# Order of the opening loads, place of the first tile's input and of one routing comparison in an attention and mixture-of-experts kernel

## The chip, the cores and the metric

One core of a Trainium2 chip runs the whole kernel. The metric is the device time of one execution in microseconds. A span is the time from the first to the last instruction in the profile; the execution's own time is a little longer than its span.

## What is computed

The reference takes 32 sequences of 256 positions and 256 features. Per sequence it is one attention followed by a layer with 8 experts:

```
q = x + embed[stage]                      # one bias per sequence and feature
o = softmax(q @ side.T) @ side            # side is key and value
t = rmsnorm(o) * norm_w
two of 8 experts by softmax(t @ gate.T), weights renormalised
h1 = t @ w1.T + 2 * (t @ a1[e].T) @ b1[e].T      # h3 likewise
act = silu(h1) * h3
y = sum over the two experts of weight * (act @ w2.T + 2 * (act @ a2[e].T) @ b2[e].T)
out = x + y
```

All of it is in float32. The kernel splits each matmul operand into a high and a low part and adds three products (high by high, high by low, low by high).

## The kernel before, in words

**Two stages.** Attention goes sequence by sequence, 32 steps, numbered 0 to 31. The expert stage goes in 16 tiles of 512 tokens (two sequences each), and each tile in 8 chunks. Attention writes its transposed result to a scratch tensor in device memory (`t_scratch`), and the expert stage reads it back as `t_in`.

**Every engine has its program written out by hand**, with semaphores between them. In attention step c:

- TensorE (`pe step`): scores of sequence c; transposes of q and k of sequence c+1, only for sequences up to 5 (L1404); one weight transpose job (L1397); the gate matmuls of c-2 (L1475, once per step, so a clock for the steps); attention times value of c-1 (L1351 to L1353); the transposes of the softmax (L1459); in steps 0 to 8 a second job.
- VectorE (`dve step`): row maximum of the scores (L1022), low part of k (L1006), then `beside(c - 1)`, the routing of the first four sequences cut in pieces, then the gate's read-out (L1036), the block transposes of q and k of c+2 (L988, L995), low part of the softmax (L1027).
- ScalarE: high parts, exponentials, copy of the result to `oT` (L794), which waits until the store of two sequences earlier has left the buffer.
- GpSimd (`pool step`): bias of sequence c+2 (`add_bias`, L666 for sequences up to 5, L650 for later ones), low part of q (L655), low part of value (L642).

Sequences from 6 on (`TURNED`) come in as pairs of blocks by `load_x_pair` and `load_k_pair` and are turned on VectorE; sequences 0 to 5 come in as rows by `load_xs` and `load_kv`. All these tiles are rings of four buffers.

**SyncE issues almost all transfers, in one order.** The opening list (L502 to L530) interleaves the first sequences with the weights: after `load_xs(4)` it stores the bias, loads w2 and b1, `load_kv(4)`, b3, a2 (L523), b2 in two parts (L525, 64-byte runs), waits for the stored bias and reads it back in four parts (L529). Only then does `step(1)` begin, with `load_xs(5)` (L451) ahead of `store(0)`; `load_kv(5)` (L457) stands in `step(2)` behind a pair load and ahead of `store(1)`. A weight job on TensorE uses a2 in steps 8 and 9 and b2 in step 9.

**The first tile's input.** `t_in` of tile 0 lies over the staging buffers of w1, so `load_scaled_part(0)` waits for all 20 weight jobs (the last is in step 9) and for stores 0 to 3. Two loads of 256 KB (one per sequence) and one broadcast of 256 KB (`rstd`, after the routing results were stored in step 22) are issued behind the stores of steps 23, 24 and 25. VectorE multiplies `t_in` by `rstd` in steps 28 and 29 (L1129).

**The routing of the first four sequences** runs on VectorE as small 128x64 operations: `route_copy` (copies the logits, takes their maximum, compares for equality, L1056) in VectorE's step 11, `route_hot1` (L1059 to L1061) in step 12, and so on to step 20. Later groups are routed inside the expert stage in one piece.

Of the kernel before, what the change touches and what calls it, by code (L numbers as in the profile page):

```python
# [29 lines left out]
AXIS = mybir.AxisListType  # L30

P = 128
BATCH, S, D = 32, 256, 256
# [4 lines left out]
DC = D // P  # L38
# [13 lines left out]
TURNED = range(6, BATCH)  # L52
# [3 lines left out]
def adaln_moe_ffn(nc, x, side, itok, embed, norm_w, w1, w3, w2, gate_w, a1, b1, a3, b3, a2, b2, out):  # L56
    ctx = ExitStack()
    with ctx:
        def sem(name):
            return ctx.enter_context(nc.semaphore(name))  # L60
# [4 lines left out]
        def sb(stack, name, shape, dt=F32):  # L65
            return stack.enter_context(nc.sbuf_tensor(name, shape, dt))
# [37 lines left out]
        g_logits = sb(ctx, "g_logits", [P, GCOLS, E])  # L104
        g_z = sb(ctx, "g_z", [P, GCOLS])
        g_top1 = sb(ctx, "g_top1", [P, GCOLS])
        g_top2 = sb(ctx, "g_top2", [P, GCOLS])
        g_best = sb(ctx, "g_best", [P, GCOLS])
        g_key = sb(ctx, "g_key", [P, GCOLS, E])
# [29 lines left out]
        a2_in = sb(early, "a2_in", [ER, F])  # L139
        b2_in = sb(early, "b2_in", [P, DC, E, R])  # L140
# [65 lines left out]
        a2_loaded = sem("a2_loaded")  # L206
        b2_loaded = sem("b2_loaded")
# [140 lines left out]
        ROUTE_STEP = JOB_STEPS[-1] + 1  # L348
# [16 lines left out]
        DVE_BIAS = 4  # L365
        ROWS_STEP = ROUTE_STEP + 10
        FIRST_ROWS_STEP = ROWS_STEP + 2
        SCALED_STEPS = range(FIRST_ROWS_STEP + 1, FIRST_ROWS_STEP + 4)
        MASK_STEP = BATCH - 4
        T0_STEPS = range(27, 29)  # L370

# [68 lines left out]
        def _(sp):  # L440
# [7 lines left out]
            def load_xs(c):  # L448
                if c >= RING:
                    sp.wait_ge(q_ready, c - RING + 1)  # L450
                sp.dma_start(x_in[c % RING][:, :, :], x_rows[bass.ds(SC * c, SC)].rearrange("k p d -> p k d")  # L451
                             ).then_inc(xs_loaded[c % RING], 16)

            def load_kv(c):
                if c >= RING:
                    sp.wait_ge(value_lo_ready, c - RING + 1)
                sp.dma_start(kv[c % RING][:, :, :], side_rows[bass.ds(SC * c, SC)].rearrange("k p d -> p k d")  # L457
                             ).then_inc(kv_loaded[c % RING], 16)

            def load_x_pair(c):  # L460
                if c - RING in TURNED:
                    sp.wait_ge(q_turned, turned_no(c - RING + 1))
                else:
                    sp.wait_ge(q_ready, c - RING + 2)
                for g in range(P // BLK):
                    rows = x_pair[pair_at(c)][g * BLK:(g + 1) * BLK].rearrange("p k h d -> p (k h d)")
                    sp.dma_start(rows.rearrange("p (n y) -> p n y", n=2 * BLOCKS),  # L467
                                 x_blocks[g][:, BLOCKS * c:BLOCKS * (c + 2)]).then_inc(x_pair_loaded[pair_at(c)], 16)

            def load_k_pair(c):  # L470
                if c - RING in TURNED:
                    sp.wait_ge(k_turned, turned_no(c - RING + 1))
                for g in range(P // BLK):
                    rows = k_pair[pair_at(c)][g * BLK:(g + 1) * BLK].rearrange("p k n -> p (k n)")
                    sp.dma_start(rows.rearrange("p (n y) -> p n y", n=2 * BLOCKS),
                                 side_blocks[g][:, BLOCKS * c:BLOCKS * (c + 2)]).then_inc(k_pair_loaded[pair_at(c)], 16)

            def store(c):
                sp.wait_ge(oT_copied, c + 1)
                sp.dma_start(t_scratch[bass.ds(P * c, P), :].rearrange("p (n s) -> p n s", s=P).rearrange(  # L480
                             "p (d h) s -> p d h s", d=DC), oT[c % 2][:, :, :, 0:P]
                             ).then_inc(t_stored[c % 2], 16)
# [8 lines left out]
            def step(c):  # L491
                if c % 2 == 0 and c + 4 in TURNED:
                    load_x_pair(c + 4)
                if c % 2 == 1 and c + 3 in TURNED:
                    load_k_pair(c + 3)
                if 5 <= c + 3 < BATCH:
                    load_kv(c + 3)
                if c + 4 < BATCH and c + 4 not in TURNED:
                    load_xs(c + 4)
                store(c - 1)  # L500

            load_kv(0)  # L502
# [16 lines left out]
            sp.dma_start(w2_in[:, :, :], w2.rearrange("(c p) f -> p c f", p=P)).then_inc(w2_loaded, 16)  # L519
            sp.dma_start(b1_in[:, :, :], b1.rearrange("e (p j) r -> p e (j r)", j=FC)).then_inc(b_loaded, 16)  # L520
            load_kv(4)
            sp.dma_start(b3_in[:, :, :], b3.rearrange("e (p j) r -> p e (j r)", j=FC)).then_inc(b_loaded, 16)
            sp.dma_start(a2_in[:, :], a2.rearrange("e r f -> (e r) f")).then_inc(a2_loaded, 16)  # L523
            for c in range(DC):
                sp.dma_start(b2_in[:, c], b2[:, c * P:(c + 1) * P, :].rearrange("e p r -> p e r")  # L525
                             ).then_inc(b2_loaded, 16)
            sp.wait_ge(bias_stored, 16)
            for g in range(P // BLK):
                sp.dma_start(bias_rep[g * BLK:(g + 1) * BLK], bias_scratch.rearrange("(j s) b -> s j b", s=BLK)  # L529
                             ).then_inc(bias_rep_loaded, 16)  # L530
            for c in range(1, ROWS_STEP):
                step(c)


            def load_t_seq(c, b):
                sp.dma_start(t_in[c % 2][:, b].rearrange("p c s -> p (c s)"), t_seqs[2 * c + b]
                             ).then_inc(tile_loaded[c % 2] if c else scaled_loaded, 16)
# [7 lines left out]
            def load_scale(c, w):  # L545
                row = scale_scratch[w, bass.ds(KT * c, KT)].rearrange("k n -> (k n)")
                sp.dma_start((rho, rstd)[w][c % 2][:, :], row.partition_broadcast(P)
                             ).then_inc(tile_loaded[c % 2] if c or w == 0 else scaled_loaded, 16)
# [12 lines left out]
            def load_scaled_part(k):  # L561
                if k == 0:
                    sp.wait_ge(wT_ready, JOBS)
                    for p in range(2):
                        sp.wait_ge(t_stored[p], 32)
                if k == 2:
                    sp.wait_ge(rows_stored, 32)
                    load_scale(0, 1)
                else:
                    load_t_seq(0, k)  # L570
# [19 lines left out]
                sp.wait_ge(out_stored[c % 2], out_count(c))  # L590


            for c in range(ROWS_STEP, BATCH):
                step(c)
                if c == FIRST_ROWS_STEP:
                    store_rows(0)
                if c in SCALED_STEPS:
                    load_scaled_part(c - SCALED_STEPS[0])
                if c == MASK_STEP:
                    load_masks(0)  # L600
                    load_scale(0, 0)
# [347 lines left out]
        def _(dve):  # L949
# [94 lines left out]
            def link(r, k, ins):  # L1044

                ins.then_inc(route_chain, 1)
                dve.wait_ge(route_chain, ROUTE_OPS * r + k)

            def bcast(ap):
                return ap.unsqueeze(2).to_broadcast([P, GCOLS, E])  # L1050
# [3 lines left out]
            def pick_best(r, k, best):  # L1054
                link(r, k, nc.vector.tensor_reduce(best[:, :], g_logits[:, :, :], AXIS.X, ALU.max))
                link(r, k + 1, nc.vector.tensor_tensor(g_key[:, :, :], g_logits[:, :, :], bcast(best[:, :]), ALU.is_equal))  # L1056

            def pick_hot(r, k, hot):
                link(r, k, nc.vector.tensor_tensor(g_key[:, :, :], g_key[:, :, :], rank, ALU.mult))  # L1059
                link(r, k + 1, nc.vector.tensor_reduce(g_best[:, :], g_key[:, :, :], AXIS.X, ALU.max))  # L1060
                link(r, k + 2, nc.vector.tensor_tensor(hot[:, :, :], g_key[:, :, :], bcast(g_best[:, :]), ALU.is_equal))  # L1061

            def route_copy(r):
                cols = bass.ds(GCOLS * r, GCOLS)
                dve.wait_ge(gate_read, GROUP * r + GROUP)
                link(r, 1, nc.vector.tensor_scalar(g_logits[:, :, :], logits[:, cols, :], 1.0, None, ALU.mult))
                nc.vector.scalar_tensor_tensor(g_eps[:, :], row_sum[:, cols], EPS, row_sum[:, cols], ALU.mult, ALU.mult
                                               ).then_inc(eps_ready, 1)
                dve.wait_ge(eps_ready, r + 1)
                link(r, 2, nc.vector.tensor_tensor(g_z[:, :], mean_sq[:, cols], g_eps[:, :], ALU.add))  # L1070
                pick_best(r, 3, g_top1)

            def route_hot1(r):
                pick_hot(r, 5, g_hot1)

            def route_rest(r):
# [13 lines left out]
            def route_first(r):  # L1090
                route_copy(r)
                route_hot1(r)
# [592 lines left out]
```

## Time and profile before

| | us |
|---|---|
| three runs, median (lowest to highest) | 1292.85 (1291.66 to 1294.93) |
| the profiled execution's own time | 1292.7 |
| its span | 1290.9 |
| TensorE busy in the span | 1280.8 (99%) |
| VectorE, ScalarE, GpSimd busy | 858.6, 531.7, 262.3 |
| mean granted TensorE clock | 0.999 |

Attention fills about the first 165 us, the expert stage the rest. The span is compared with the profiled execution's own time; 1.8 us lie outside it. That execution stands 0.15 us under the median of the three runs.

### The profile page before, as it was taken

How to read it: one execution, taken by the hardware profiler on the slowest of the kernel's cores; microseconds unless marked ns; L12 is line 12 of the kernel's file. 1: busy time of each engine (PE TensorE's matmuls, PEld its weight loads, DVE VectorE, ACT ScalarE, POOL GpSimd, SP SyncE). 2: the span in 40 equal slices, each digit the busy share in tenths (PEclk: the TensorE clock that was granted, in tenths of full speed). 3: DMA queues.
4: the chain of work that ended last, by engine and by line, in shares of the span. 5: the costliest groups of instructions: out<-in, count | busy, mean ns of one | idle time of the engine just before them, and what ended most of it. 6: DMA issues, size and time to landing. Idle time of an engine off the chain costs nothing.

```text
span 1290.9 us, 18409 instructions
## 1 busy us (share of the span) xinstructions
PE 1280.8 (99%) x7078; PEld 1116.5 (86%) x7078; DVE 858.6 (67%) x1584; ACT 531.7 (41%) x991; POOL 262.3 (20%) x213
## 2 busy tenths in 40 slices
PE   9999999999999999999999999999999999999998
PEld 8999988888888888888888888888888888888887
DVE  6899856656675676657665676566665766565656
ACT  6878843333433334333332343333433343233332
POOL 2778720202020201102020202020110202020200
PEclk9999999999999999999999999999999999999999
DMA  8889830100102020202010010202020201002000
GB/s 276 226 229 235 222 90 1 59 17 22 53 2 74 1 74 3 74 1 67 8 43 33 14 61 2 74 1 74 2 74 1 74 1 48 28 9 66 1 17 17
DMA packets 121248, 76.55 MB, mean 59 GB/s; under 512 B 63162, under 2 KB 112200, under 8 KB 121032
## 3 DMA queue, kind: packets, MB, share of 16 engines
q1 hardware_dynamic: 120848, 75.35, 20.8%
q8 instruction: 56, 0.92, 0.3%
q14 instruction: 32, 0.26, 0.1%
q10 hardware_dynamic: 312, 0.02, 0.0%
HBM read 58.21 MB, written 17.14 MB: 58 GB/s over the span
## 4 chain that ended last, share of the span: by engine, by line
PE 95%; DVE 2%; SPq 1%; DMA 1%; POOL 0%; ACT 0%; issue 0%; DVEq 0%; POOLq 0%
PE bank L1352 30%; PE bank L1351 30%; PE bank L1353 30%; PE bank L1475 2%; PE bank L1459 1%; DMA x_pair<-in_x 0%; PE bank L1397 0%; SPq L467 0%; PE bank L1363 0%; DVE neg_max L1022 0%; SPq L529 0%; DVE q L988 0%; DMA kv<-in_fside_BxSxS 0%; SPq L457 0%; SPq L523 0%; DVE kT_lo L1006 0%
## 5 line engine op out<-in xcount | busy, mean ns | idle before, releaser
L1223 DVE TENSOR_TENSOR act_a<-silu_a,bank 128x512 f32<-128x512 f32 x128 | 87.7, 685 | 211.5 <-PE bank L1353 195.0
L872 ACT ACTIVATE br_hi<-act_br 128x512 fp32r<-128x512 f32 x128 | 81.0, 633 | 187.7 <-DVE act_br L1234 187.7
L865 ACT ACTIVATE silu_b<-bank 128x512 f32<-128x512 f32 x128 | 76.3, 596 | 187.8 <-PE bank L1353 187.0
L689 POOL TENSOR_TENSOR t_lo<-t_in,t_hi 128x512 fp32r<-128x512 f32 x32 | 40.6, 1290 | 552.4 <-ACT t_hi L852 552.2
L1352 PE MATMUL bank<-w2T_lo,s_hi 128*128 128x256 f32 x512 | 144.7, 283 | 0.0
L1353 PE MATMUL bank<-w2T_hi,s_lo 128*128 128x256 f32 x512 | 143.3, 280 | 0.0
L1351 PE MATMUL bank<-w2T_hi,s_hi 128*128 128x256 f32 x512 | 142.7, 279 | 0.0
L1231 DVE TENSOR_TENSOR act_b<-silu_b,bank 128x512 f32<-128x512 f32 x128 | 88.0, 687 | 80.9 <-PE bank L1353 80.0
L861 ACT ACTIVATE silu_a<-bank 128x512 f32<-128x512 f32 x128 | 75.7, 592 | 134.8 <-PE bank L1353 134.7
L708 POOL TENSOR_TENSOR v_lo<-v_full,v_hi 128x512 fp32r<-128x512 f32 x64 | 94.5, 1508 | 136.6 <-ACT v_hi L857 136.6
L1244 DVE TENSOR_TENSOR br_lo<-act_br,br_hi 128x512 fp32r<-128x512 f32 x128 | 104.8, 819 | 5.3 <-ACT br_hi L872 2.8
L1238 DVE TENSOR_TENSOR act_s<-act_a,act_br 128x512 f32<-128x512 f32 x128 | 103.2, 806 | 4.4
L1351 PE MATMUL bank<-t_hi,w1T_hi 128*128 128x512 f32 x256 | 100.4, 392 | 0.0
L1234 DVE TENSOR_TENSOR act_br<-act_b,rho 128x512 f32<-128x512 f32 x128 | 97.2, 760 | 4.4
L1353 PE MATMUL bank<-t_hi,w1T_lo 128*128 128x512 f32 x256 | 99.9, 390 | 0.0
L1351 PE MATMUL bank<-v_hi,b1T_hi 128*128 128x512 f32 x256 | 99.8, 390 | 0.0
L1352 PE MATMUL bank<-t_lo,w1T_hi 128*128 128x512 f32 x256 | 99.7, 390 | 0.0
L1352 PE MATMUL bank<-v_lo,b1T_hi 128*128 128x512 f32 x256 | 99.7, 390 | 0.0
L1351 PE MATMUL bank<-v_hi,b3T_hi 128*128 128x512 f32 x256 | 99.7, 389 | 0.0
L1352 PE MATMUL bank<-v_lo,b3T_hi 128*128 128x512 f32 x256 | 99.6, 389 | 0.0
L1353 PE MATMUL bank<-v_hi,b1T_lo 128*128 128x512 f32 x256 | 99.6, 389 | 0.0
L1351 PE MATMUL bank<-t_hi,w3T_hi 128*128 128x512 f32 x256 | 99.6, 389 | 0.0
(204 smaller groups left out, 3218.1 us busy)
## 6 DMA issues: line engine op xcount, KB each, us to landing
kv<-in_fside_BxSxS SPq DMA_DIRECT2D x32, 256.0 KB, 3.7
t_scratch<-oT SPq DMA_DIRECT2D x32, 256.0 KB, 3.4
t_in<-t_scratch SPq DMA_DIRECT2D x32, 256.0 KB, 4.8
x_out<-in_x SPq DMA_DIRECT2D x16, 512.0 KB, 3.9
out<-x_out SPq DMA_DIRECT2D x30, 256.0 KB, 4.1
x_pair<-in_x SPq DMA_DIRECT2D x52, 128.0 KB, 3.3
k_pair<-in_fside_BxSxS SPq DMA_DIRECT2D x52, 128.0 KB, 3.2
rstd<-scale_scratch SPq DMA_DIRECT2D x16, 256.0 KB, 6.3
```

What stands on the lines that cost most here:

```text
L708: nc.gpsimd.tensor_tensor(v_lo[k][:, :], v_full[k][:, :], f32(v_hi[k][:, :]), ALU.subtract).then_inc(v_lo_ready, 1)
L861: nc.scalar.activation(silu_a[j % 2][:, :], h1_bank[j % 2][:, :], ACT.Silu).then_inc(silu_a_ready, 1)
L865: nc.scalar.activation(silu_b[:, :], h1_bank[j % 2][:, :], ACT.Silu).then_inc(silu_b_ready, 1)
L872: nc.scalar.activation(br_hi[j % 2][:, :], act_br[j % 2][:, :], ACT.Copy).then_inc(br_hi_ready, 1)
L1223: nc.vector.tensor_tensor(act_a[j % 2][:, :], silu_a[j % 2][:, :], h3_bank[j % 2][:, :], ALU.mult).then_inc(act_a_ready, 1)
L1231: nc.vector.tensor_tensor(act_b[:, :], silu_b[:, :], h3_bank[j % 2][:, :], ALU.mult).then_inc(act_b_ready, 1)
L1234: nc.vector.tensor_tensor(act_br[j % 2][:, :], act_b[:, :], rho[c % 2][:, :], ALU.mult).then_inc(act_br_ready, 1)
L1238: nc.vector.tensor_tensor(act_s[j % 2][:, :], act_a[j % 2][:, :], act_br[j % 2][:, :], ALU.add).then_inc(act_s_ready, 1)
L1244: low = nc.vector.tensor_tensor(br_lo[j % 2][:, :], act_br[j % 2][:, :], f32(br_hi[j % 2][:, :]), ALU.subtract)
L1351: nc.tensor.matmul(dst, w_hi, x_hi, start=start, stop=False, skip_group_check=not grouped)
L1352: nc.tensor.matmul(dst, w_hi, x_lo, start=False, stop=False, skip_group_check=not grouped)
L1353: return nc.tensor.matmul(dst, w_lo, x_hi, start=False, stop=stop, skip_group_check=not grouped)
```

## The change

Three things, and none adds or removes an instruction that computes or a byte that is moved.

1. SyncE's opening list: `load_xs(5)` goes from step 1 to behind `load_kv(4)`; `load_kv(5)` goes from step 2 to behind the read-back of the bias; a2 goes behind step 2, and b2's two parts behind step 3.
2. The two loads of the first tile's `t_in` go from behind steps 23 and 24 to behind steps 12 and 16; the `rstd` broadcast goes from behind step 25 to behind step 24.
3. The equality comparison behind the first maximum goes from the end of `route_copy` to the head of `route_hot1`, one VectorE step later. In the expert stage the two are called one after the other, so their order there is the same.

```
-        SCALED_STEPS = range(FIRST_ROWS_STEP + 1, FIRST_ROWS_STEP + 4)
+        SCALED_STEPS = (ROUTE_STEP + 2, ROUTE_STEP + 6, FIRST_ROWS_STEP + 2)
...
-                if 5 <= c + 3 < BATCH:
+                if 6 <= c + 3 < BATCH:
                     load_kv(c + 3)
-                if c + 4 < BATCH and c + 4 not in TURNED:
-                    load_xs(c + 4)
                 store(c - 1)
...
             load_kv(4)
+            load_xs(5)
             sp.dma_start(b3_in ...)
-            sp.dma_start(a2_in ...)
-            for c in range(DC):
-                sp.dma_start(b2_in ...)
             sp.wait_ge(bias_stored, 16)
             for g in range(P // BLK):
                 sp.dma_start(bias_rep ...)
-            for c in range(1, ROWS_STEP):
+            load_kv(5)
+            for c in range(1, SCALED_STEPS[0]):
                 step(c)
+                if c == 2:
+                    sp.dma_start(a2_in ...)
+                if c == 3:
+                    for dc in range(DC):
+                        sp.dma_start(b2_in ...)
...
-            for c in range(ROWS_STEP, BATCH):
+            for c in range(SCALED_STEPS[0], BATCH):
                 step(c)
...
                 if c in SCALED_STEPS:
-                    load_scaled_part(c - SCALED_STEPS[0])
+                    load_scaled_part(SCALED_STEPS.index(c))
...
             def route_copy(r):
...
-                pick_best(r, 3, g_top1)
+                link(r, 3, nc.vector.tensor_reduce(g_top1 ..., ALU.max))

             def route_hot1(r):
+                link(r, 4, nc.vector.tensor_tensor(g_key, g_logits, bcast(g_top1), ALU.is_equal))
                 pick_hot(r, 5, g_hot1)
```

## Rows read from the trace of the kernel before

**Rows 1.** The page: busy time of each engine, share of the span, instructions.
```profile
PE 1280.8 (99%) x7078; PEld 1116.5 (86%) x7078; DVE 858.6 (67%) x1584; ACT 531.7 (41%) x991; POOL 262.3 (20%) x213
```

**Rows 2.** Waits of TensorE, whole span: waiter, releaser, us in total, times, longest.
```profile
...
PE bank L1351 <- DVE probT_lo L1027: 0.9, 2, 0.7
...
PE bank L1351 <- POOL qT_lo L655: 0.7, 1, 0.7
...
```

**Rows 3.** TensorE in order of time, 23 to 41 us: start, length, instruction, idle before.
```profile
23.97 0.37 PE L1351 MATMUL bank<-kT_hi,qT_hi 128*128 128x256 f32 x1
...
30.02 0.37 PE L1351 MATMUL bank<-kT_hi,qT_hi 128*128 128x256 f32 x1
...
33.26 0.66 PE L1404 MATMUL bank<-ident,q 128*128 128x128 f32 x4 [1.56 <-POOL q L666]
34.60 0.66 PE L1404 MATMUL bank<-ident,kv 128*128 128x128 f32 x4 [0.69 <-DMA kv<-in_fside_BxSxS]
...
40.33 0.37 PE L1351 MATMUL bank<-kT_hi,qT_hi 128*128 128x256 f32 x1
```

**Rows 4.** Busy time by stretch: PE, PEld, DVE, ACT, POOL, granted clock, DMA share, GB/s.
```profile
24.00:32.00 8.00, 7.69 (x66) 7.40 (x64) 4.40 (x11) 4.39 (x12) 1.59 (x2) 1.00 0.75 159
32.00:40.00 8.00, 6.05 (x37) 5.82 (x38) 5.66 (x13) 4.78 (x12) 6.06 (x7) 0.79 0.97 250
...
128.00:136.00 8.00, 8.00 (x71) 8.00 (x70) 7.17 (x20) 6.87 (x18) 6.69 (x7) 1.00 1.03 254
```

**Rows 5.** SyncE's issues in order of time, 13 to 32 us.
```profile
13.98 3.37 SPq L457 DMA_DIRECT2D kv<-in_fside_BxSxS  x1
...
17.90 3.29 SPq L523 DMA_DIRECT2D a_in<-in_L_ffn_a  x1
...
27.07 0.45 SPq L451 DMA_DIRECT2D x_pair<-in_x  x1
...
31.01 1.10 SPq L457 DMA_DIRECT2D kv<-in_fside_BxSxS  x1
```

**Rows 6.** Transfers of the stretch 16 to 28 us: issues, KB each, us to landing.
```profile
kv<-in_fside_BxSxS SPq DMA_DIRECT2D x1, 256.0 KB, 9.0
x_pair<-in_x SPq DMA_DIRECT2D x1, 256.0 KB, 4.1
```

**Rows 7.** The chain that ended last, 70 to 95 us: first and last VectorE link.
```profile
71.01 0.69 DVE neg_max L1022
...
94.47 0.59 DVE probT_lo L1027
```

**Rows 8.** Line 1056, then VectorE and GpSimd in order of time, 73 to 80 us.
```profile
L1056 DVE TENSOR_TENSOR g_key<-g_logits,g_top x16: 224/224/1270, 73.5 to 1035.7; 128x64 f32<-128x64 f32 x16
...
73.45 1.27 DVE L1056 TENSOR_TENSOR g_key<-g_logits,g_top 128x64 f32<-128x64 f32 x1
...
78.27 0.20 DVE L1059 TENSOR_TENSOR g_key<-g_key,rank_key 128x64 f32<-128x64 f32 x1
...
73.35 1.29 POOL L642 TENSOR_TENSOR value_lo<-kv,value_hi 128x512 fp32r<-128x512 f32 x1 [0.64 <-ACT value_hi L775]
...
79.40 1.29 POOL L642 TENSOR_TENSOR value_lo<-kv,value_hi 128x512 fp32r<-128x512 f32 x1 [1.41 <-ACT value_hi L775]
```

**Rows 9.** SyncE's issues, 128 to 140 us: first and last load of tile 0's input.
```profile
128.89 0.53 SPq L536 DMA_DIRECT2D t_in<-t_scratch  x1
...
139.01 0.62 SPq L547 DMA_DIRECT2D rstd<-scale_scratch  x1
```

**Rows 10.** Waits of VectorE, 137 to 160 us.
```profile
DVE bank L995 <- DMA k_pair<-in_fside_BxSxS: 2.2, 2, 1.2
```

**Rows 11.** TensorE's gate matmuls of steps 29 to 31, 150 to 161 us.
```profile
150.90 1.09 PE L1475 MATMUL bank<-oT 128*128 128x136 f32 x8
...
155.43 1.09 PE L1475 MATMUL bank<-oT 128*128 128x136 f32 x8
...
159.62 1.09 PE L1475 MATMUL bank<-oT 128*128 128x136 f32 x8
```

More of the change, by code:

```diff
@@ L521, in _ @@
             load_kv(4)
+            load_xs(5)
             sp.dma_start(b3_in[:, :, :], b3.rearrange("e (p j) r -> p e (j r)", j=FC)).then_inc(b_loaded, 16)
-            sp.dma_start(a2_in[:, :], a2.rearrange("e r f -> (e r) f")).then_inc(a2_loaded, 16)
-            for c in range(DC):
-                sp.dma_start(b2_in[:, c], b2[:, c * P:(c + 1) * P, :].rearrange("e p r -> p e r")
-                             ).then_inc(b2_loaded, 16)
             sp.wait_ge(bias_stored, 16)
@@ L530, in _ @@
                              ).then_inc(bias_rep_loaded, 16)
-            for c in range(1, ROWS_STEP):
+            load_kv(5)
+            for c in range(1, SCALED_STEPS[0]):
                 step(c)
+                if c == 2:
+                    sp.dma_start(a2_in[:, :], a2.rearrange("e r f -> (e r) f")).then_inc(a2_loaded, 16)
+                if c == 3:
+                    for dc in range(DC):
+                        sp.dma_start(b2_in[:, dc], b2[:, dc * P:(dc + 1) * P, :].rearrange("e p r -> p e r")
+                                     ).then_inc(b2_loaded, 16)
             def load_t_seq(c, b):
@@ L1070, in route_copy @@
                 link(r, 2, nc.vector.tensor_tensor(g_z[:, :], mean_sq[:, cols], g_eps[:, :], ALU.add))
-                pick_best(r, 3, g_top1)
+                link(r, 3, nc.vector.tensor_reduce(g_top1[:, :], g_logits[:, :, :], AXIS.X, ALU.max))
             def route_hot1(r):
+                link(r, 4, nc.vector.tensor_tensor(g_key[:, :, :], g_logits[:, :, :], bcast(g_top1[:, :]), ALU.is_equal))
                 pick_hot(r, 5, g_hot1)
```

## Prediction

> **What bounds the kernel now.** I read the page's busy times first: TensorE is busy for 1280.8 of 1290.9 us, so some 10 us is idle and everything else is matmul [rows 1]. In the list of TensorE's waits I looked only for those that the change can touch. Three places remain, all in attention: two stalls at 31.7 us on sequence 5's q and k [rows 3], two on the softmax's low part while VectorE routes the first group, and one at 149 us on a late low part of q [rows 2]. After attention TensorE waits for nothing, so what attention saves reaches the end of the kernel undiminished. The third view is the busy time by stretch, for the granted clock: it is 1.00 everywhere near these places but 0.79 in 32 to 40 us [rows 4], right behind the first stall.
>
> **Part A, the opening loads.** Scores of step 3 begin at 23.97, of step 4 at 30.02, of step 5 at 40.33 [rows 3]. Steps 3 and 4 do the same work (scores, transposes of q and k, two weight jobs, gate, attention), so the normal length is 30.02 - 23.97 = 6.05 us, and step 4 takes 10.31: **4.26 us too long**. A second way to the same number: idle 8.00 - 7.69 = 0.31 and 8.00 - 6.05 = 1.95, and a clock of 0.79 for 8 us costs 0.21 x 8 = 1.68, together 3.94 [rows 4]. So only half of the loss is waiting; the rest is the clock at the lower of its two levels (1.2 instead of 2.4 GHz) after the wait. I take 4.26, since it contains matmuls that the busy time counts as full.
>
> Does the new order remove it? TensorE wants q of sequence 5 at 33.26 - 1.56 = 31.70 [rows 3]. Its rows were issued at 27.07 and landed 4.1 later, at 31.2 [rows 5, 6], so from landing to the transposes takes 2.1 us (GpSimd's two bias additions). They must land by 29.6. In the new order they are issued when `load_kv(4)` has been issued, 13.98 + 3.37 = 17.35 [rows 5]. With an empty queue they land at 21.5 (4.1), with the queue that `load_kv(4)` met at 26.4 (9.0) [rows 6]. Both are early, by 3.2 us at worst, and GpSimd reaches this addition in its step 3, about a step ahead of TensorE. Sequence 5's k is wanted at about 32.1. Its load moves behind the bias read-back. SyncE spent 17.90 to 27.07 on a2, b2 and that read-back [rows 5]; a2 alone held it for 3.29. If all the waiting for queue space stayed, k would be issued at about 27.6 and land at 31.7 with 4.1; if it goes with a2 and b2, at 23 and 27. Either is in time. `load_kv(5)` adds a wait on the low part of value 1, finished before SyncE gets there.
>
> What is queued behind what moved: a2 now stands ahead of `load_k_pair(6)`, `load_kv(6)` and `store(2)`, b2 ahead of the loads for 8 and 7 and `store(3)`. At worst a2 costs its 3.29 again. But SyncE enters step 1 some 3 us earlier than 27.07 with one load less before `store(0)` and one less before `store(1)`, so it is ahead before it pays. `load_k_pair(6)` is the tightest; VectorE's turn of k leaves 1 to 2 us before TensorE's scores of 6. a2 and b2 themselves are used in steps 8 and 9, some 25 us later. The moved bytes fit: the DMA engines are busy 0.75 in 24 to 32 us and 0.97 in the next stretch [rows 4], so 2 us of idle transfer time stands just where SyncE was held up. I book **-4.26**; ends are -3 (a2's 3.29 over those 2 us makes a late pair cost 1.3) and -4.3.
>
> **Part B, the comparison.** From 71.01 to 94.47 the chain that ended last runs through VectorE [rows 7]: its steps are longer than TensorE's, so a microsecond less there is one less on the path. The comparison took 1.27 there and 0.224 at the median of its 16 executions [rows 8]. It began 0.10 us after GpSimd's subtraction (73.35, 1.29 long) and ended with it, 74.72 against 74.64: it stood behind it, 1.27 - 0.22 = 1.05 lost [rows 8]. The new place is in front of the multiplication at 78.27. That multiplication takes 0.20, and GpSimd's next subtraction starts at 79.40 [rows 8]: the whole chain of four operations, lengthened by 0.25, fits in front of it with about 0.2 us to spare. Both times hang on the same row maximum (GpSimd's by way of the exponentials and the high part of value), so this holds although the step moves. I take **-1.05**. Ends: 0, if the operation meets another GpSimd instruction or if the 1.27 was the price of a first execution, since only the first of 16 shows it; -1.3, if a later operation gets out of GpSimd's way as well.
>
> The Trainium skill (SBUF — State Buffer, section "Who interferes with whom") says that a VectorE instruction with two SBUF inputs and a GpSimd instruction that reads SBUF shut each other out, and that the order of issue decides who waits. By that rule the price belongs to the overlap and stays behind (-1.05); read as a first execution it would travel along (0). The trace agrees with the rule: the end at 74.72 follows GpSimd's 74.64.
>
> **Part C, the first tile's input.** Three transfers of 256 KB left SyncE in 128.89 to 139.01 [rows 9], while the DMA engines were at 1.03 with 254 GB/s [rows 4]. At that rate one is 0.262 MB / 254 GB/s = 1.03 us, three are 3.1. A step moves four such blocks (x, key, value, result), 1.05 MB in 4.19 us, or 250 GB/s, so there is next to no room to catch up, and the lead of the rings is eaten: VectorE waits 2.2 us for pairs of k [rows 10] and TensorE 0.7 for q [rows 2]. The step after the stall takes 155.43 - 150.90 = 4.53 against 4.19 for the next [rows 11], 0.34 more. What the change can win lies between 0 (nothing gets better) and 0.67 + 0.34 = 1.0; with two of three transfers gone I take **-0.9**. In their new places each of the two adds 1.03 us of transfer to a stretch where VectorE makes the steps longer than 4.19, with four steps between them. Three in a row were needed for a stall before, so I book 0 for them; if the cover is gone they cost up to 2 x 1.03. The new waits of `load_scaled_part(0)` (all weight jobs, stores 0 to 3) are long past in step 12, so nothing queues behind them. `rstd` one step earlier needs the rows stored in step 22, two steps back.
>
> **The sum.** 4.26 + 1.05 + 0.9 = 6.2 us. Against the profiled execution's own time, 1292.7 (span 1290.9 and 1.8 around it; 0.15 under the median), this gives **1286.5 us**. About 0.3%, 3.9 us, is what a measurement of this kernel can tell from no change: the three runs lie 3.3 us apart.
>
> **The rivals.**
> 1. *The stall travels with the comparison.* For it: only the first of 16 executions is long. Against: it ends with GpSimd's instruction. Time: 1286.5 + 1.05 = 1287.5.
> 2. *The transfers become the pace.* Before, idle transfer time stood in 24 to 32 us; the new order uses it up, and all steps then come 4 to 5 us earlier with the same bytes. If the two `t_in` loads delay the rings by their full length and the stall near the end stays, 2.06 + 0.9 come back: 1289.5. For it: 250 of 254 GB/s is needed in a normal step. Against: the rings run two steps ahead, and loads are apart.
> 3. *Slower: a late load in mid-attention stalls TensorE and drops its clock.* One such event cost 3.9 to 4.26 us in step 4. If the backlog of `t_in` in steps 12 and 16 outlasts the rings' lead (some 2 us) both times, 2 x 3.9 = 7.8 is lost against 6.2 won: 1294.3. Against: the stall of 0.67 at 149 us left the clock at 1.00, and it needed three transfers.
> 4. *The change does not free step 4*, because SyncE stays as late as before. Then only B and C remain: 1290.8. Against: even the late ends above are in time.
>
> **How the numbers follow.** Forecast 0.62, rival 1 0.14, rival 2 0.17, rival 3 0.04, rival 4 0.03. Faster by over 0.3% means below 1289.0: the forecast, rival 1 and a small part of rival 2, 0.78. Within 0.3%: most of rival 2, rival 4 and the better part of rival 3, 0.19. Slower by over 0.3%: 0.03. Range: the low end is 4.3 + 1.3 + 1.0 = 6.6 off, 1286.1, less the 1.2 by which the fastest run lies under the median, 1284.9; the high end covers rival 2 with half a microsecond of scatter, 1290.2.
>
> **What would show it.** Right: no TensorE wait on q of sequence 5 or on kv, clock 1.00 in 24 to 40 us, step 4 about 6.05 long; the first L1056 at 0.22 to 0.3 us; the chain in 67 to 90 us shorter by 1 us; no TensorE wait on the low part of q near 143 us, and VectorE's waits on k pairs below 1 us. Wrong: a new TensorE wait in steps 5 to 7 on sequence 6 (a2 in front of its pair), or VectorE waiting for k pairs behind steps 12 and 16, or a clock below 1.00 anywhere but the start.

## The result and the profile after

The changed kernel takes **1287.83 us**, the median of five runs (1286.18 to 1289.31), against 1292.85 (1291.44 to 1294.97, five runs). The ratio is 0.9957, with an interval of 0.9941 to 0.9974. The profiled execution of after is the slowest of its five, 1289.31 us with a span of 1287.5. It is 3.4 us below the profiled execution of before, while the medians lie 5.0 apart. A second profiled execution of the same kernel (`again`, below) took 1286.48. So a single pair of profiles is not enough here, and the study reads 14 of them.

The page of after, engine line: TensorE's work is unchanged [rows 1].

```profile
PE 1280.9 (99%) x7078; PEld 1117.3 (87%) x7078; DVE 857.6 (67%) x1584; ACT 532.0 (41%) x991; POOL 261.9 (20%) x213
```

**The opening.** First the stretches of after that answer to [rows 4], with the columns given there (the last one lies about where the stall near the end now is), then TensorE in order of time, then SyncE's issues.

```profile
24.00:32.00 8.00, 8.00 (x72) 7.83 (x70) 5.93 (x18) 6.60 (x19) 3.41 (x4) 1.00 1.08 274
32.00:40.00 8.00, 8.00 (x72) 8.00 (x70) 6.75 (x16) 6.59 (x16) 5.32 (x6) 1.00 0.74 155
...
136.00:144.00 8.00, 7.11 (x60) 6.82 (x59) 5.62 (x14) 5.78 (x14) 5.67 (x5) 1.00 0.95 239
```

```profile
25.93 0.36 PE L1354 MATMUL bank<-kT_hi,qT_hi 128*128 128x256 f32 x1
...
31.98 0.37 PE L1354 MATMUL bank<-kT_hi,qT_hi 128*128 128x256 f32 x1
...
33.49 0.60 PE L1407 MATMUL bank<-ident,q 128*128 128x128 f32 x4
33.93 0.60 PE L1407 MATMUL bank<-ident,kv 128*128 128x128 f32 x4
...
37.95 0.36 PE L1354 MATMUL bank<-kT_hi,qT_hi 128*128 128x256 f32 x1
```

```profile
16.75 0.47 SPq L451 DMA_DIRECT2D x_pair<-in_x  x1
...
17.78 4.97 SPq L524 DMA_DIRECT2D bias_rep<-bias_scratch  x4
22.80 0.45 SPq L457 DMA_DIRECT2D kv<-in_fside_BxSxS  x1
...
26.86 0.63 SPq L530 DMA_DIRECT2D a_in<-in_L_ffn_a  x1
```

Sequence 5's rows are issued at 16.75 instead of 27.07 and its key at 22.80 instead of 31.01 [rows 5]. The two transposes carry no idle time any more, step 4 is 37.95 - 31.98 = 5.97 long instead of 10.31 [rows 3], the clock stays at 1.00, and the DMA share of 24 to 32 us rises from 0.75 to 1.08 [rows 4]. All of that is as forecast. What was not: the scores of step 3 begin at 25.93, in before at 23.97. After enters step 3 two microseconds *later*.

**The comparison.** Line 1076 of after is the moved comparison, eight of the 16 executions that line 1056 had [rows 8]; below it VectorE and GpSimd around it and around the place that it moved to.

```profile
L1076 DVE TENSOR_TENSOR g_key<-g_logits,g_top x8: 203/224/226, 74.6 to 1025.9; 128x64 f32<-128x64 f32 x8
```

```profile
73.22 1.28 POOL L657 TENSOR_TENSOR qT_lo<-q,qT_hi 128x512 fp32r<-128x512 f32 x1
...
82.50 1.30 POOL L657 TENSOR_TENSOR qT_lo<-q,qT_hi 128x512 fp32r<-128x512 f32 x1
...
74.57 0.20 DVE L1076 TENSOR_TENSOR g_key<-g_logits,g_top 128x64 f32<-128x64 f32 x1
...
83.41 0.48 DVE L1061 TENSOR_TENSOR g_key<-g_key,rank_key 128x64 f32<-128x64 f32 x1
```

The first comparison takes 0.20 us instead of 1.27. It starts 0.07 behind the end of GpSimd's subtraction (73.22 + 1.28 = 74.50). TensorE, which waited 0.9 for VectorE's low part of the softmax there [rows 2], has no wait in 66 to 97 us, and the chain that ended last holds no VectorE piece between 66 and 95 us, where in before it held 71.01 to 94.47 [rows 7].

**The first tile's input.** The end of attention did not behave as forecast. VectorE's waits in 137 to 160 us of after, answering to [rows 10]:

```profile
DVE bank L997 <- DMA k_pair<-in_fside_BxSxS: 2.1, 1, 2.1
```

The chain of after that ended last, 130 to 140 us (start, length, what):

```profile
130.63 0.55 SPq L480
131.22 0.62 SPq L549
131.89 0.47 SPq L475
132.41 0.56 SPq L475
133.01 0.57 SPq L475
133.63 4.67 DMA k_pair<-in_fside_BxSxS
138.33 0.73 DVE bank L997
139.05 0.59 DVE probT_lo L1029
```

Read it from the end: TensorE waits for VectorE's low part of the softmax, VectorE had waited 2.13 for the key pair of sequences 28 and 29, whose last part landed 4.67 after its issue began, and right ahead of its issues in SyncE's order stands the `rstd` broadcast (131.22), one of the operations that the change moved. TensorE loses 0.90 there (busy 7.11 of 8.00 in 136 to 144 us, above): one late pair took the place of the stall on q in [rows 2].

**A clock for all profiles.** The gate matmuls come once per step, as in [rows 11]; in after their starts at steps 2, 10, 17, 26 and 31 are

```profile
22.69 1.09 PE L1478 MATMUL bank<-oT 128*128 128x136 f32 x8
...
64.22 1.09 PE L1478 MATMUL bank<-oT 128*128 128x136 f32 x8
...
94.97 1.09 PE L1478 MATMUL bank<-oT 128*128 128x136 f32 x8
...
133.59 1.09 PE L1478 MATMUL bank<-oT 128*128 128x136 f32 x8
...
156.22 1.09 PE L1478 MATMUL bank<-oT 128*128 128x136 f32 x8
```

Their differences cut attention into the stretches that the three parts touch. This is done for every profiled execution of the study in the table below. The order of its rows is by opening (old, then new). From the start of step 31's gate matmuls to the end of its own time every execution takes 1133.07 to 1133.18 us, so whatever differs between any two of them differs in attention.

| execution | step 2 at | 2 to 10 (opening) | 10 to 17 (comparison) | 17 to 26 | 26 to 31 (input) | own time |
|---|---|---|---|---|---|---|
| before | 20.74 | 45.88 | 32.04 | 38.58 | 22.38 | 1292.70 |
| before2 (before, again) | 20.70 | 48.77 | 32.05 | 38.57 | 24.10 | 1297.27 |
| part2 (input alone) | 20.85 | 45.29 | 32.05 | 38.56 | 22.41 | 1292.24 |
| part3 (comparison alone) | 22.93 | 41.74 | 30.75 | 38.60 | 24.05 | 1291.15 |
| parts23 (no opening) | 23.00 | 41.56 | 30.75 | 38.63 | 21.04 | 1288.16 |
| part1 (opening alone) | 22.67 | 41.53 | 32.04 | 38.56 | 23.88 | 1291.77 |
| parts12 (no comparison) | 22.46 | 41.53 | 32.04 | 38.56 | 21.05 | 1288.79 |
| parts13 (no input) | 22.25 | 41.53 | 30.75 | 38.59 | 23.74 | 1289.93 |
| after | 22.69 | 41.53 | 30.75 | 38.62 | 22.63 | 1289.31 |
| again (after, again) | 21.10 | 41.52 | 30.77 | 38.61 | 21.40 | 1286.48 |
| rstd25 | 22.86 | 41.53 | 30.75 | 38.63 | 22.47 | 1289.32 |
| early3 | 20.84 | 41.55 | 30.76 | 38.59 | 21.05 | 1285.91 |
| tin79 | 22.24 | 41.53 | 30.75 | 38.60 | 21.03 | 1287.25 |
| tin79r23 | 22.59 | 41.57 | 30.75 | 38.58 | 21.10 | 1287.73 |

Before to after: 1.95 longer up to step 2, then -4.35, -1.29, +0.04, +0.25, together -3.40. Before to `again`: +0.36 - 4.36 - 1.27 + 0.03 - 0.98 = -6.22, the predicted 6.2. Two questions follow. Why does step 2 come at two different times, and is the opening worth its 4.35 in both? And is the input worth nothing or something?

### The profile page after: what moved, and what is told of

Its sections match the earlier page's. It is cut to its first block, busy times and chain, and to the rows that moved or that the text cites. A ratio compares the mean times of both kernels' runs of the same rounds, so it can differ in the third digit from the quotient of the medians.

```text
span 1287.5 us, 18409 instructions
## 1 busy us (share of the span) xinstructions
PE 1280.9 (99%) x7078; PEld 1117.3 (87%) x7078; DVE 857.6 (67%) x1584; ACT 532.0 (41%) x991; POOL 261.9 (20%) x213
## 4 chain that ended last, share of the span: by engine, by line
PE 98%; SPq 1%; DVE 1%; DMA 0%; ACT 0%; issue 0%; DVEq 0%
PE bank L1354 31%; PE bank L1355 31%; PE bank L1356 31%; PE bank L1478 2%; PE bank L1462 1%; PE bank L1400 1%; DMA k_pair<-in_fside_BxSxS 0%; PE bank L1366 0%; PE bank L1407 0%; SPq L475 0%; SPq L467 0%; ACT prob L783 0%; SPq L457 0%; PE bank L1449 0%; DVE neg_max L1024 0%
```

## The experiments

**Each part alone.** The edits are the three numbered parts of the diff, each put into the kernel before: for `part1` the opening list, for `part2` the input's steps 12, 16 and 24, for `part3` the comparison.

```
part1:  +            load_xs(5)                    # behind load_kv(4)
        +            load_kv(5)                    # behind the bias read-back; a2, b2 behind steps 2, 3
part2:  +        SCALED_STEPS = (ROUTE_STEP + 2, ROUTE_STEP + 6, FIRST_ROWS_STEP + 2)
part3:  -                pick_best(r, 3, g_top1)   # maximum stays, comparison to the head of route_hot1
```

> The opening loads alone. Theory (three parts that add up): from the gate matmuls of step 2 to those of step 10 it takes 41.5 us as in the changed kernel, against 45.9 before; steps 10 to 17 stay at 32.0 and step 4 takes about 6.05; TensorE waits for nothing in 24 to 40 us and the clock stays at 1.00 there; ratio about 0.9967 (1292.85 - 4.3). Rival (transfers set the pace): the 4.3 us won are partly given back before step 27, with more than one TensorE wait behind late pairs of q or k; ratio 0.998 or more.

> The first tile's input alone (steps 12, 16 and 24 instead of 23, 24 and 25), opening and comparison as before. Theory A (the earlier place of the broadcast, right ahead of a pair of k, is what stalls): steps 26 to 31 take 22.4 to 22.7 us as in both kernels, with a TensorE wait near the broadcast. Theory B (the stall of the changed kernel comes only from steps that run earlier, with the transfers at their limit): with the slower steps of before no TensorE wait is left in steps 23 to 31 and they take 21.4 to 21.6 us.

> The comparison one step later, alone. Theory (it stood behind GpSimd's subtraction): its first execution takes 0.22 to 0.35 us instead of 1.27, and steps 10 to 17 take 30.7 to 31.0 us instead of 32.0. Rival (price of a first execution): the first one still takes about 1.27 us in its new place, and steps 10 to 17 take 32.0 us.

`part1`, timed: 1291.21 (1288.89 to 1291.97) against 1291.82 (1290.52 to 1295.74), ratio 0.9991 (0.9982 to 1.0), about 1.1 us by the ratio and 0.6 by the medians. By the ratio that is a quarter of the 4.26, and the interval reaches from 0 to 2.3. Its profile shows the stretch from step 2 to 10 at 41.53, 4.35 below before, but it comes to step 2 at 22.67. Its last stretch (26 to 31), 23.88, is 1.50 longer than in the profile of before, as if part of the gain were given back there, which was the rival; but `before2` below, which gained nothing, has 24.10. `part2` (1292.24) still has the stall on sequence 5, 45.29 - 41.53 = 3.76, and its last stretch, 22.41, is as long as before's 22.38, as theory A has it; `rstd25` below tests that theory. `part3` (1291.15) gave the surprise: it has the *old* opening list, yet the same stretch takes 41.74. Its rows of sequence 5 are issued as late as in before, and TensorE finds q in time. Two views of `part3`, SyncE's issues and TensorE in order of time:

```profile
26.74 0.45 SPq L451 DMA_DIRECT2D x_pair<-in_x  x1
```

```profile
33.73 0.60 PE L1405 MATMUL bank<-ident,q 128*128 128x128 f32 x4
```

In before, TensorE asked for that q at 31.70 and got it at 33.26 [rows 3]; here it asks at 33.73. The loads did not move; TensorE came two microseconds later. The first comparison takes 0.20 in its new place, and its stretch is 30.75, 1.29 below the others.

**The changed kernel and the kernel before once more.** No edit.

> The changed kernel once more, for what belongs to one execution and what to the kernel. Theory: gate matmuls of step 2 to step 31 take 133.5 us again, with the wait of VectorE on a pair of k in step 26 and one TensorE wait of about 0.9 us behind it; only the time up to step 2 (22.7 us in the first profile, 20.7 in that of the kernel before) moves. Rival: SyncE's 2.60 us for the issue of the routing rows in step 22 was chance; with about 0.6 us there the stall is gone and steps 26 to 31 take some 21.5 us.

> The kernel before once more. If its opening is the early one (step 2 at 20.7 to 21.1 us): steps 3 and 4 together some 4 us too long and step 10 at 66 to 66.7 us. If it is the late one (22.2 to 22.9 us): no such stall, step 10 at 64.3 to 64.9 us. Steps 10 to 17 take 32.05 us in either, and steps 26 to 31 take 22.4 to 24 us.

`again` took 1286.48 with step 2 at 21.10. The issue of the routing rows took 1.89 in it, VectorE waited 1.0 for one pair, and the last stretch is 21.40. In `before2` (1297.27) step 2 is at 20.70, the old order stalls, and by 7.24 us (48.77 - 41.53) instead of 4.35, where some 4 had been expected: the transfers are later still (the rows of sequence 5 issued at 27.81). TensorE's waits and the stretches of `before2`:

```profile
PE bank L1404 <- POOL q L666: 2.5, 1, 2.5
PE bank L1404 <- DMA kv<-in_fside_BxSxS: 1.8, 1, 1.8
```

```profile
32.00:40.00 8.00, 4.02 (x20) 3.78 (x21) 3.52 (x6) 3.87 (x9) 5.06 (x5) 0.69 1.04 260
40.00:48.00 8.00, 8.00 (x63) 8.00 (x63) 6.41 (x20) 5.73 (x15) 5.13 (x5) 0.88 0.88 222
```

Again somewhat over half of the loss is waiting (2.5 + 1.8 = 4.3), and the clock makes most of the rest: (0.31 + 0.12) x 8 = 3.4 us by the two stretches.

**Two openings.** The table has executions with step 2 at 20.70 to 21.10 (five) and at 22.24 to 23.00 (nine). Both kinds appear with the old and with the new order, and `after` and `again` are the same kernel. They part behind the first matmuls. TensorE from its start, in `after`

```profile
1.03 2.93 PE L1366 MATMUL bank<-gram_diag 128*128 128x128 f32 x12 [1.03 <-DVE gram_diag L953]
...
4.88 1.65 PE L1366 MATMUL bank<-gram_diag 128*128 128x128 f32 x6
```

and in `again`:

```profile
1.03 2.93 PE L1366 MATMUL bank<-gram_diag 128*128 128x128 f32 x12 [1.03 <-DVE gram_diag L953]
...
4.59 0.94 PE L1366 MATMUL bank<-gram_diag 128*128 128x128 f32 x6
```

Same start, same first twelve; then six equal matmuls take 0.94 in one and 1.65 in the other. From start to start, one of the twelve takes 0.24 in both (2.87 and 2.86 us to the next instruction), one of the six 0.24 in `after` and 0.13 in `again`. So every execution begins at half pace, and the two kinds differ in when it ends: between 3.9 and 4.8 us in the five with an early step 2, between 8 and 10.7 us in the nine with a late one, and among the nine, the later it ends, the later step 2 comes (22.24 to 23.00). TensorE is busy without a gap from 1.03 us up to there in both kinds, and the profiles show a granted clock of 1.00 throughout. The changed order begins only at about 17 us, so it can't be the cause. What ends the half pace, stays open.

**The opening's worth in the other direction**: the change without its opening list.

```
parts23:   old opening list
           + SCALED_STEPS = (ROUTE_STEP + 2, ROUTE_STEP + 6, FIRST_ROWS_STEP + 2)
           + comparison at the head of route_hot1
```

> Input and comparison changed, the opening loads left in their old order: what the opening is worth in the whole. Theory of the prediction (4.26 us in every execution): median some 1292, 4.3 above the changed kernel's 1287.8. Theory formed from the first runs (two openings: the gate matmuls of step 2 come at 20.7 to 21.1 us or at 22.2 to 22.9 us; only in the early one does the old order stall in step 3 or 4, so step 10 is reached at 66.1 to 66.6 or at 64.7 us, against 62.5 or 64.1 with the new order): median 1289 to 1290.5, about 2 above, and the profiled execution shows one of these two pairs.

1288.93 (1287.9 to 1292.27), ratio 0.9978 (0.9968 to 0.9988): 1.1 us above the changed kernel by the medians, 2.7 by the ratios (0.0021 x 1292). Its profile is one with the late step 2 (23.00), and there the old order costs 0.03 in the stretch from 2 to 10. The upper end of its runs, 1292.27, lies 3 us above that of the changed kernel, which fits a stall in some of them; none that stalled was profiled here. The granted clock that is on record for every run says more. It is 1.000 in eight of the ten runs, and 0.998 and 0.997 in the two slowest, 1290.59 and 1292.27. Over all versions, it is below 1.000 in 24 of the 64 runs with the old opening list, down to 0.997, and in 3 of the 53 with the new one, never below 0.999. The profiled stalls stand at 0.999 (before, `part2`) and 0.997 (`before2`). An estimate from these: if each of the 24 of 64 is a stall, of 5.1 us as in the mean of the three profiled (4.35, 3.76, 7.24), it makes 1.9 us for the average execution.

**The change without its comparison, and without its input.**

```
parts12:   -  comparison at the head of route_hot1     + pick_best(r, 3, g_top1)
parts13:   -  SCALED_STEPS = (ROUTE_STEP + 2, ROUTE_STEP + 6, FIRST_ROWS_STEP + 2)
           +  SCALED_STEPS = range(FIRST_ROWS_STEP + 1, FIRST_ROWS_STEP + 4)
```

> Opening and the first tile's input changed, the comparison left where it was. Additive: steps 10 to 17 take 32.05 instead of 30.75 us and the whole is 1.3 us slower than the changed kernel, some 1289. Rival (transfers set the pace in the late steps): the 1.3 us give the transfers time, the late wait on a pair of k is gone, steps 26 to 31 take 21.4 us, and the whole is within 0.5 us of the changed kernel.

> Opening and comparison changed, the first tile's input left in steps 23 to 25. Theory (the earlier the steps come, the more the late loads stall, and moving the input is what keeps the gain): steps 26 to 31 take 23.5 to 24.5 us, 1 to 2.5 more than in the changed kernel; median 1289 to 1290. Rival (parts add up, and moving the input is worth nothing): 1287.8 as the changed kernel.

`parts12`: 1288.69, 0.9972 (0.9962 to 0.9982). Its stretch from 10 to 17 is 32.04, as in all five executions with the old place; the nine with the new place have 30.75 to 30.77. It is 0.9 us above the changed kernel by the medians, 1.9 by the ratios. Its last stretch is short, 21.05, as the rival had it for slower steps; but `parts23`, with the comparison moved, has 21.04, so the slower steps are not needed for that. `parts13`: 1288.24 (1286.59 to 1289.93), 0.9967 (0.9956 to 0.9978). By the times alone the input's worth can't be told from nothing (0.4 us by the medians, 1.3 by the ratios, and the intervals overlap). Its profile shows 23.74 in the last stretch, and VectorE's waits for key pairs:

```profile
DVE bank L997 <- DMA k_pair<-in_fside_BxSxS: 3.8, 2, 1.9
```

Before had 2.2 [rows 10], part3 3.6: the profiled execution of before was the mildest of the five with late input (loaded in steps 23 to 25).

**Is the broadcast to blame?** In after's chain `rstd` stands right ahead of the late pair. `rstd25` puts it back to step 25, behind the pair.

```
-        SCALED_STEPS = (ROUTE_STEP + 2, ROUTE_STEP + 6, FIRST_ROWS_STEP + 2)
+        SCALED_STEPS = (ROUTE_STEP + 2, ROUTE_STEP + 6, FIRST_ROWS_STEP + 3)
```

> The changed kernel with the broadcast of rstd one step later (step 25, behind the pair of k for 28, ahead of a pair of x). Theory (the broadcast ahead of a pair of k, which is the load with the least lead, makes the late stall): no TensorE wait in steps 23 to 31, steps 26 to 31 take 21.4 us, median 0.5 to 1 us under the changed kernel, some 1286.8. Rival (the lead is already lost before, through transfers at their limit and the store of the routing rows in step 22): VectorE still waits 0.7 us or more for the pair of k for 28, and steps 26 to 31 take 21.4 to 22.6 us as in the two executions of the changed kernel.

1287.72 (1287.38 to 1289.32), 0.9963 (0.995 to 0.9976), no different from the changed kernel. The last stretch is 22.47, VectorE waits for two pairs, those of 26 and 30 (1.1 together), and TensorE 1.1. So the stall does not need a broadcast right ahead of a pair.

**All three loads early.** `early3` takes the broadcast out of the stretch as well. It leaves the scales out: the broadcast goes out in step 14, before they exist, and carries rows of x of the same size, so the first tile's result is not the reference's.

```
-        SCALED_STEPS = (ROUTE_STEP + 2, ROUTE_STEP + 6, FIRST_ROWS_STEP + 2)
+        SCALED_STEPS = (ROUTE_STEP + 2, ROUTE_STEP + 6, ROUTE_STEP + 4)
...
-                    sp.wait_ge(rows_stored, 32)      # now ahead of the next loads of scales
-                    load_scale(0, 1)
+                    row = x_rows[...]                # rows of x in place of the scales
+                    sp.dma_start(rstd[0] ..., row.partition_broadcast(P))
```

> The changed kernel with no load of the first tile's input behind step 16: the broadcast goes out in step 14 and takes rows of x in place of the scales, so the first tile's result is not the reference's. Theory (the broadcast makes the late stall): steps 26 to 31 take 21.2 to 21.4 us and no wait of VectorE on a pair of k is left. Rival (the lead is lost without it): VectorE waits 0.5 us or more on a pair of k in steps 24 to 28 although nothing was added there.

1285.91, last stretch 21.05, and VectorE waits for no key pair in 90 to 160 us. That does not single out the broadcast: `parts23` keeps it in step 24 and takes 21.04, without such a wait either.

**Input still earlier.** `tin79` loads `t_in` in steps 7 and 9 (waiting for the weight jobs that use these buffers only), `tin79r23` also moves `rstd` to step 23.

```
-        SCALED_STEPS = (ROUTE_STEP + 2, ROUTE_STEP + 6, FIRST_ROWS_STEP + 2)
+        SCALED_STEPS = (ROUTE_STEP - 3, ROUTE_STEP - 1, FIRST_ROWS_STEP + 2)   # tin79r23: + 1
-                    sp.wait_ge(wT_ready, JOBS)
+                    sp.wait_ge(wT_ready, W3_JOB)
```

> The changed kernel with the two loads of the first tile's input in steps 7 and 9 instead of 12 and 16 (they lie only over w1's staging buffer, so they wait for the weight jobs of w1 alone). Theory (the rings' lead that the late pair of k lacks is eaten wherever steps are at their 4.2 us, and steps 5 to 8 take 5.1): leads of the pairs of k for 20 to 24 back at 7 to 8.6 us, steps 26 to 31 take 21.0 to 21.5 us, median some 1287.2, about 0.5 under the changed kernel. Rival (store of the routing rows and broadcast make the stall by themselves): steps 26 to 31 take 21.4 to 22.6 us, median 1287.8.

> The same with the broadcast in step 23, ahead of a pair of x instead of a pair of k, and a step earlier. Theory (only the sum of transfers counts): no difference from the kernel before it within 0.3 us, steps 26 to 31 at 21.0 to 21.5 us. Rival (which load stands behind the broadcast counts): no wait of VectorE on a pair of k in any step where the kernel with the broadcast in step 24 has one.

`tin79`: 1287.89 (1287.25 to 1288.44), 0.9969 (0.9957 to 0.9981). `tin79r23`: 1288.15, 0.9971 (0.9959 to 0.9982). The last stretch is 21.03 and 21.10, `tin79` has no wait for a key pair and `tin79r23` 0.7. The profile is better there than in after, but the medians are not, so no version that computes the reference's result beats the changed kernel by what can be measured.

**What makes a key pair late.** A pair is named by its first sequence. For each I took the time from its first issue to when VectorE wants it, its lead. Up to the pair of 22 it is mostly 8 to 9 us (for that of 22: before 8.60, after 8.11, tin79 8.63). Then the steps shrink to 4.2 us and it falls: 7.29 for the pair of 24, 5.77, 5.07 and 4.22 for those of 26, 28 and 30 in before; 7.07, 3.86, 4.31, 5.66 in after; 7.30, 5.74, 6.52, 7.27 in tin79. In after's chain the pair needed 138.30 - 131.89 = 6.4 from its first issue to its landing; the other pairs that VectorE waited for in before and after needed 4.6 to 6.1. In the profiles of before, after and tin79, leads of 3.9 to 5.1 us were waited for, and those from 5.7 on were not. In after a long issue of the store of the routing result ahead of the pair of 26 ate part of the lead (SyncE, in order of time):

```profile
120.51 2.60 SPq L487 DMA_DIRECT2D hot_scratch<-hot_rows  x1
123.16 0.73 SPq L489 DMA_DIRECT2D scale_scratch<-scale_rows  x1
123.94 1.95 SPq L475 DMA_DIRECT2D k_pair<-in_fside_BxSxS  x4
```

In `parts23`, whose step 17 comes 0.34 us later (95.31 against 94.97), the same issue is short and the pair leaves 1.6 us earlier; in `rstd25` (step 17 at 95.14) the issue is short too, but a store ahead of it is long, and the pair is as late as in after:

```profile
120.86 0.64 SPq L487 DMA_DIRECT2D hot_scratch<-hot_rows  x1
...
122.33 2.19 SPq L475 DMA_DIRECT2D k_pair<-in_fside_BxSxS  x4
```

```profile
120.92 1.55 SPq L480 DMA_DIRECT2D t_scratch<-oT  x1
122.52 0.64 SPq L487 DMA_DIRECT2D hot_scratch<-hot_rows  x1
...
123.99 1.98 SPq L475 DMA_DIRECT2D k_pair<-in_fside_BxSxS  x4
```

The length of that one issue doesn't decide: it took 0.63 or 0.64 in before, parts12, parts13, parts23, rstd25, early3 and tin79, 1.39 to 2.00 in before2, tin79r23, part2, part1, again and part3, and 2.60 in after; rstd25 stalls with a short one, and tin79r23, with 1.39, takes 21.10. What separates the nine executions with the two loads moved is when the pair of 26 leaves SyncE, counted from the gate matmuls of step 17: 26.94 to 27.73 us in the five whose last stretch is 21.03 to 21.10, 27.82 to 28.97 in the four with 21.40 to 22.63. In the five with the old places it does not (26.95 to 28.35, last stretch 22.38 to 24.10); there the loads of the input still stand behind this pair. No run changed this time alone, so it is a correlation and not a cause that was shown; why an issue is sometimes long was not found.

## Why the prediction was right or wrong

**The total.** 1287.83 was measured and 1286.5 forecast, 5.0 us won instead of 6.2. The signs of the parts held; part A's size as an average did not, and two of the terms missed their bounds or ends. That the total came within 1.3 us is in part luck: A was booked too large by 1.6 to 3.2 us and C too small by about 1, and the two errors partly offset each other.

**Part A, right mechanism, the step that failed is its size.** The prediction took 4.26 from one execution and booked it for every one. In the executions with an early step 2, the old order stalled by 4.35, 3.76 and 7.24 us over 41.53, and the new order had nothing of it (`again`, `early3`: 41.52, 41.55). In those with a late step 2 the old order lost only 0.21 (`part3`) and 0.03 (`parts23`). So the term is about 4 us in one kind of execution and about 0 in the other. Averaged it measured about 1.1 alone, and between 1.1 and 2.7 on top of the other two parts; the estimate from the clocks of all runs, 1.9, lies between. The steps behind the term held: the landing times were early enough, no key or row of sequence 6 was late because a2 stood ahead, and 24 to 32 us took up the transfers (share 1.08). What was missed is *when TensorE asks*: 31.7 was taken as fixed, and it is 33.0 to 33.8 where step 2 comes late, as in nine of the 14 executions. The booked 4.26 held for before's profiled execution, and the average of all executions was asked for. Rival 4 (the order doesn't free step 4) did not happen, yet its result, most of the gain of A absent, does in those executions, for a reason that it didn't name.

**Part B, right, a little small.** -1.29 in the stretch, against -1.05 with an end of -1.3. The comparison alone gave 1.07. The rest came, as that end allowed, from later operations: the one that takes the first choice out of the logits went from 0.50 to 0.25, the copy of the choices from 0.51 to 0.23; in before both had ended 0.07 and 0.10 behind a subtraction of GpSimd's. One went the other way: a multiplication of the chain now meets GpSimd's subtraction (82.50 to 83.80) and takes 0.48 instead of about 0.2, ending 0.09 behind it. The four add up to 1.32 of the 1.29. Rival 1 (the 1.27 belongs to a first execution and travels) is excluded: the first execution is the shortest, 0.203. The rule of the Trainium skill (SBUF — State Buffer, "Who interferes with whom"), that a VectorE instruction with two SBUF inputs and a GpSimd instruction that reads SBUF shut each other out, agrees with both rows, the first comparison and this multiplication: the price left the place of the overlap and came back, smaller, where there was a new one.

**Part C, right in sign, too small by the profiles.** The term was -0.9 with ends 0 and 1.0. In the profiled pair it looked like a loss of 0.25. Over the executions of the table, late input takes 22.38 to 24.10 (mean of five 23.63) and steps 12, 16 and 24 take 21.04 to 22.63 (mean of five 21.71): 1.9 won, though each group is spread over 1.6 or 1.7 us and they overlap; the timed runs give 0.4 to 1.3 (`parts13`). The bound of 1.0 was the loss of the mildest execution. The mechanism, transfers at the DMA engines' rate eating the rings' lead, is what the leads show, but two of three loads gone did not remove all of it: VectorE still waited 2.1 for a pair in after and 1.0 in again, where below 1 was forecast. The loads in steps 12 and 16 themselves show no cost where they are issued (17 to 26 takes 38.56 to 38.63 in all). Of the remaining 1.6 us between after and the 21.04 of parts23, nothing is settled beyond the shrinking lead and the later issue of the pair of 26.

**Rivals 2 and 3.** The transfers did not become the pace: with steps 2 to 10 shorter by 4.35 the next stretches were as short as ever. Of rival 2 only the stall near the end came, in after and `rstd25`, and not in `parts23`. The late load that stalls and drops the clock did not come either; after is at 1.00 throughout. The event that rival 3 priced (3.9 to 4.26) is real, and it is the old order's, at 7.24 in `before2`.

**What moved the profiled times about.** After (1289.31) to again (1286.48), 2.83: 1.59 up to step 2 and 1.23 in the last stretch. Against before's profile, the one shows half of the predicted gain and the other all of it.

## What to carry to other kernels

A stall read from one execution is a race between two clocks, here the loads and TensorE. Before booking it for every execution, ask what sets when the waiting engine arrives, and take several profiles if the runs scatter by as much as the term. Divide the span by an instruction that comes once per step: stretches that repeat to 0.02 us (the comparison's) and those that vary by 1 to 7 us (opening, end of attention) are then seen at once, and the parts of a change can be read from profiles where total times can't separate them. A load moved early pays only if the lead of the rings where it was is the thing that runs out; measure the time from issue to use, pair by pair.

## What the runs showed of the hardware

- At a granted clock of 1.00 in the profile, six equal matmuls took 0.94 or 1.65 us: all 14 executions began at half pace, which ended at 3.9 to 4.8 us in five and at 8 to 10.7 us in nine, with TensorE busy since 1.03. It put step 2 at 20.7 to 21.1 us in five executions and at 22.2 to 23.0 in nine, in both kernels. The late opening costs some 1.6 us and hides a 4 us stall of the old order.
- After a stall of 2.3 us the granted clock was 0.79 for a stretch of 8 us, after 4.3 us of waits 0.69 and then 0.88: the clock's share of the loss came near the wait's. A single wait of 1.36 us (`part3`, at 147 us) left it at 1.00.
- SyncE's issue of one store of routing results took 0.63 to 2.60 us in profiles of the same code around it, and what stands behind it in SyncE's order came later by as much: the pair of 26 left 3.43 after the store's issue began in after, 1.47 in `parts23`, 1.96 more for an issue longer by 1.96.
